# Last residual's weights split earlier into dead tiles, and the end of the program in another order

### What is the reference?

```python
x = layernorm(x + L0(x)); x = layernorm(x + L1(x)); x = layernorm(x + L2(x))   # L2: c1, c2
# L3
h  = relu(layer_norm(gat_conv(x, W1, heads=4), g1, be1)) + (x @ Wr1 + br1)      # 1024 wide; h1 = h
y  = layer_norm(gat_conv(h, W2, heads=1), g2, be2) + (h @ Wr2 + br2)            # 768 wide: g2 and r2
out = layernorm(x + y)
# gat_conv: h@W, logits from two dot products, masked softmax over the edges, alpha @ (h@W)
```

### What does the change do?

The four units of r2 are split at other times and into other places: unit 1 and unit 2 have their high parts in `att_c1` and `pair` (attention vectors of c1 and c2, dead by then), made during and behind the logits of c2; unit 3 and unit 0 have theirs in the two last places of the ring. VectorE has only unit 0 left to do in the last block. Both halves of r2 now use the same function, with three matmuls in the order high, low weights, low features. The two bias rows of r2 (`r2b`, `ln2b`) become one matmul of six rows, for which one more small load is made at the start. The aggregation of g2 comes after all 16 high products of r2's right half, not after three of its matmuls. In every layer norm the epsilon is added to the variance of the first half, scaled, so that no instruction stands between the aggregated variance and GpSimd's power. At the end the normalised g2 is added to x before r2's right half is, not behind it.

```diff
-LATE = [*range(U_V, U_V + 3), *range(U_WO, U_WO + 3), *range(U_G1, U_R1), *range(U_G2, U_END)]
+LATE = [*range(U_V, U_V + 3), *range(U_WO, U_WO + 3), *range(U_G1, U_R1), *range(U_R2 + 1, U_END),
+        *range(U_G2, U_R2), U_R2]
...
-    if U_G2 <= u < U_END:
+    if U_G2 <= u < U_R2:
         return (u - U_G2) * UNIT
+    if u in (U_R2, U_R2 + 3):
+        return (RING - 1 if u == U_R2 else RING - 2) * UNIT
...
+        def late_rounded(u, at, n):
+            if u in (U_R2 + 1, U_R2 + 2):
+                return (att_high if u == U_R2 + 1 else pair_high)[:, at:at + n]
+            return rounded(high_place(u) + at, n)
...
+                    sp.dma_start(row3[ROW_BASE[g] + 3:ROW_BASE[g] + 6, ROW_AT["r2b"][1]:ROW_AT["r2b"][1] + D],
+                                 scratch[:, ROW_LEN[0] + at:ROW_LEN[0] + at + D]).then_inc(sem("rows_ready"), 16)
...
-                pool.tensor_tensor(rstd[:, :], veps[:, :], mhalf[:, :], ALU.pow).then_inc(sem("ln_rstd"), 1)
+                pool.tensor_tensor(rstd[:, :], mv[:, 1:2], mhalf[:, :], ALU.pow).then_inc(sem("ln_rstd"), 1)
...
             def residual_rows(half):
-                add_row(A[2 + half], "r2b", half * HALF, HALF, start=half == 1, stop=False)
-                add_row(A[2 + half], "ln2b", half * HALF, HALF, stop=False)
-            second_residual(["high"])
+                g, at = ROW_AT["r2b"]
+                b = ROW_BASE[g]
+                pe.matmul(A[2 + half][:, 0:HALF], ones3[b:b + 6, :],
+                          row3[b:b + 6, at + half * HALF:at + (half + 1) * HALF], start=half == 1, stop=False)
+            second_residual(0, ["high"], range(6))
+            first_rows(A[0:2], "g2b", 0, HALF)
             logits(G[0], 1, "g2")
-            second_residual(["low"])
+            second_residual(0, ["high"], range(6, K3))
+            second_residual(0, ["low"])
             residual_rows(0)
             pe.matmul(A[2][:, 0:HALF], ident[:, :], x[:, 0:HALF], start=False, stop=True).then_inc(sem("r2_proj"), 1)
             residual_rows(1)
-            first_rows(A[0:2], "g2b", 0, HALF)
+            second_residual(1, ["high"], range(3))
             alpha_transposes(G[1], 1, "g2")
-            tail_products("high", range(3))
+            second_residual(1, ["high"], range(3, K3))
             pe.wait_ge(sem("conv_alphaT"), CONV["g2"] + 1)
             for i in range(2):
                 pe.wait_ge(sem("conv_h"), CONV_H["g2"] + i + 1)
                 pe.matmul(A[i][:, 0:HALF], alphaT4[:, 0, :], h_nat[:, i * HALF:(i + 1) * HALF],
                           start=False, stop=True).then_inc(sem("g2_agg"), 1)
-            tail_products("high", range(3, K3))
-            tail_products("low features")
-            tail_products("low weights").then_inc(sem("r2_proj"), 1)
+            second_residual(1, ["low"]).then_inc(sem("r2_proj"), 1)
...
             late_high(U_G1 + 3)
+            late_high(U_R2 + 1)
             copy_h(A[2:4], HALF, 0, "c2")
             raw_logits(1, "c2")
             exponentials(1, "c2")
+            late_high(U_R2 + 2)
             copy_alphaT(1, "c2")
             copy_h(A[2:4], HALF, 1, "c2")
+            late_high(U_R2 + 3)
...
-            act.wait_ge(sem("r1_proj"), 2)
-            for u in range(U_R2, U_END):
-                late_high(u)
+            late_high(U_R2)
...
-            def row_variance():
-                step(v.bn_aggr(mv[:, :], stats[:, :]))
-                v.tensor_scalar(veps[:, :], mv[:, 1:2], EPS, None, ALU.add).then_inc(sem("ln_var"), 1)
+            def half_stats(half, src, n):
+                step(v.bn_stats(stats[:, 6 * half:6 * half + 6], src))
+                if half == 0:
+                    step(v.tensor_scalar(stats[:, 2:3], stats[:, 2:3], n * EPS, None, ALU.add))
+            def row_variance(n):
+                v.bn_aggr(mv[:, :], stats[:, :]).then_inc(sem("ln_var"), 1)
+                v.wait_ge(sem("ln_var"), n + 1)
...
-            attention(1, "c2", False, in_logits=(U_G1 + 3,))
+            attention(1, "c2", False, in_logits=(U_G1 + 3, U_R2 + 1))
+            late_low(U_R2 + 2)
             block_end(A[0:2], "c2_agg", LAYERS + 2)
...
             low_copies(2 * LAYERS + 2, T, act_high, act_low, "act_high", "act_low")
+            late_low(U_R2 + 3)
...
             late_low(U_R2)
-            late_low(U_R2 + 1)
             terms_of(1, "g2", HALF)
-            attention(1, "g2", True, under_logits=lambda: tail_low(U_R2 + 2, 0, UNIT // 2))
-            tail_low(U_R2 + 2, UNIT // 2, UNIT)
-            tail_low(U_R2 + 3, 0, UNIT // 2)
-            tail_low(U_R2 + 3, UNIT // 2, UNIT)
+            attention(1, "g2", True)
...
             for half in range(2):
                 s = slice(half * HALF, (half + 1) * HALF)
-                v.wait_ge(sem("r2_proj"), half + 1)
-                if half == 1:
-                    step(v.tensor_tensor(x[:, s], A[3][:, 0:HALF], x[:, s], ALU.add))
+                if half == 0:
+                    v.wait_ge(sem("r2_proj"), 1)
                 step(v.scalar_tensor_tensor(x[:, s], norm[:, s], rstd[:, 0:1],
                                             x[:, s] if half == 1 else A[2][:, 0:HALF], ALU.mult, ALU.add))
-                step(v.bn_stats(stats[:, 6 * half:6 * half + 6], x[:, s]))
+                if half == 1:
+                    v.wait_ge(sem("r2_proj"), 2)
+                    step(v.tensor_tensor(x[:, s], A[3][:, 0:HALF], x[:, s], ALU.add))
+                half_stats(half, x[:, s], D)
```

More of the change, by code:

```diff
@@ L67 @@
 POOL_LOWS = [U_G2 + 2, U_G2 + 3]
-TAIL_LOWS = [(U_R2 + 2, 0), (U_R2 + 2, UNIT // 2), (U_R2 + 3, 0), (U_R2 + 3, UNIT // 2)]
-LATE = [*range(U_V, U_V + 3), *range(U_WO, U_WO + 3), *range(U_G1, U_R1), *range(U_G2, U_END)]
+LATE = [*range(U_V, U_V + 3), *range(U_WO, U_WO + 3), *range(U_G1, U_R1), *range(U_R2 + 1, U_END),
+        *range(U_G2, U_R2), U_R2]
 def low_signal(u):
@@ L75, in low_signal @@
         return "pool_late_low", POOL_LOWS.index(u) + 1
-    assert u not in (U_R2 + 2, U_R2 + 3)
     return "late_low", [v for v in LATE if v not in POOL_LOWS].index(u) + 1
@@ L183, in gnn_kernel @@
         h_nat = sb("h_nat", [P, D3])
-        pair = sb("pair", [P, 2, D])
+        pair, (pair_high,) = sb_under("pair", [P, 2, D], [("pair_high", [P, 2 * D], F32R)])
+        att_c1, (att_high,) = sb_under("att_c1", [P, 2 * D], [("att_high", [P, 2 * D], F32R)])
         agg_full = pair[:, 0, :].rearrange("p (k n) -> p k n", k=KC)
@@ L188, in gnn_kernel @@
         mv = sb("mv", [P, 2])
-        veps = sb("veps", [P, 1])
         mhalf = sb("mhalf", [P, 1])
@@ L237, in gnn_kernel @@
         V0 = 12 * P
-        att = {"c1": sb("att_c1", [P, 2 * D])[:, :], "c2": pair[:, :, :].rearrange("p a n -> p (a n)")[:, 0:2 * D],
+        att = {"c1": att_c1[:, :], "c2": pair[:, :, :].rearrange("p a n -> p (a n)")[:, 0:2 * D],
                "g1": part(V0, 2 * D3), "g2": part(V0 + 2 * D3, 2 * D)}
@@ L310, in _ @@
                                      ).then_inc(sem("rows_ready"), 16)
+                    g, at = ROW_AT["ln2b"]
+                    sp.dma_start(row3[ROW_BASE[g] + 3:ROW_BASE[g] + 6, ROW_AT["r2b"][1]:ROW_AT["r2b"][1] + D],
+                                 scratch[:, ROW_LEN[0] + at:ROW_LEN[0] + at + D]).then_inc(sem("rows_ready"), 16)
             sp.dma_start(blk[:, :], blk_in).then_inc(sem("blk_in"), 16)
@@ L422, in _ @@
                 pool.tensor_tensor(rounded(place(u), UNIT), ring[:, place(u):place(u) + UNIT],
-                                   rounded(high_place(u), UNIT).bitcast(F32), ALU.subtract
+                                   late_rounded(u, 0, UNIT).bitcast(F32), ALU.subtract
                                    ).then_inc(sem("pool_late_low"), 1)
@@ L489, in late_products @@
                         u = u0 + b // UNIT
-                        wh, wl = high_place(u) + b % UNIT, place(u) + b % UNIT
+                        wh, wl = late_rounded(u, b % UNIT, w), place(u) + b % UNIT
                         if ready is not None:
@@ L498, in late_products @@
                                 layer_unit(LAYERS, u % REGION)
-                            pe.matmul(bank_[:, 0:w], high[:, k, :], rounded(wh, w),
+                            pe.matmul(bank_[:, 0:w], high[:, k, :], wh,
                                       start=(k == 0 and not after_rows), stop=False)
@@ L502, in late_products @@
                         else:
-                            mm = pe.matmul(bank_[:, 0:w], low[:, k, :], rounded(wh, w), start=False,
+                            mm = pe.matmul(bank_[:, 0:w], low[:, k, :], wh, start=False,
                                            stop=(stop and k == chunks - 1))
@@ L600, in _ @@
             keep_warm(T[0], W_ROWS)
-            pe.wait_ge(sem("rows_ready"), 32)
+            pe.wait_ge(sem("rows_ready"), 48)
             for half in range(2):
@@ L956, in _, with second_residual @@
                               ).then_inc(sem("g2_proj"), 1)
[L958 to L975, removed]
-            def residual_rows(half):
```

(35 more changed lines are left out.)

### What does the profiler show before the change?

The page is one execution under the profiler, slowest core; times in us unless marked ns, Lnnn a source line. Parts: engine busy times, 40 slices in busy tenths (PEclk is TensorE's granted clock), DMA queues, the critical chain, the costliest instruction groups (busy, mean ns, idle before and its releaser), DMA issues.

```text
span 255.6 us, 3564 instructions
## 1 busy us (share of the span) xinstructions
PE 237.8 (93%) x1318; PEld 189.9 (74%) x1328; DVE 201.6 (79%) x419; ACT 136.0 (53%) x206; POOL 35.5 (14%) x34
## 2 busy tenths in 40 slices
PE   7999989997999999999997999899999999999990
PEld 4587888787969996885884969675565578899770
DVE  0967999869986998799997788859842538979894
ACT  3155595767983799315563654972232215867100
POOL 4000000650065006500000000000000000092000
PEclk9999999999999999999997999999999999999997
DMA  7999999881988399999729545017063006600001
GB/s 266 405 342 363 421 412 408 332 341 33 383 339 297 104 364 422 412 404 386 324 92 420 231 150 222 0 56 296 0 246 124 0 3 235 258 3 0 1 0 62
DMA packets 12573, 58.52 MB, mean 229 GB/s; under 512 B 2630, under 2 KB 3078, under 8 KB 12422
## 3 DMA queue, kind: packets, MB, share of 16 engines
q1 hardware_dynamic: 12556, 58.30, 59.1%
HBM read 57.82 MB, written 0.47 MB: 228 GB/s over the span
## 4 chain that ended last, share of the span: by engine, by line
PE 58%; DVE 27%; issue 6%; ACT 5%; POOL 2%; POOLq 0%; DVEq 0%
PE bank L461 10%; PE bank L643 5%; PE bank L631 5%; PE bank L633 5%; DVE lows L1307 5%; PE bank L499 4%; DVE nodes L1454 3%; PE bank L501 3%; PE bank L434 3%; PE bank L503 3%; PE bank L891 3%; DVE highs L1486 3%; POOL rstd L404 2%; DVE norm L1365 2%; DVE lows L1486 1%
## 5 line engine op out<-in xcount | busy, mean ns | idle before, releaser
L1307 DVE TENSOR_TENSOR lows<-ring,highs 128x1536 fp32r<-128x1536 f32 x24 | 48.9, 2069 | 1.2 <-ACT highs L1015 1.1
L1015 ACT CAST highs<-ring 128x1536 fp32r<-128x1536 f32 x30 | 42.4, 1481 | 5.0 <-DMA ring<-in_stream 5.0
L631 PE MATMUL bank<-highs,act_parts 128*128 128x384 f32 x108 | 37.2, 345 | 2.4 <-DVE lows L1307 2.4
L633 PE MATMUL bank<-lows,act_parts 128*128 128x384 f32 x108 | 36.5, 338 | 0.0
L404 POOL TENSOR_TENSOR rstd<-veps,mhalf 128x1 f32<-128x1 f32 x9 | 4.9, 550 | 205.6 <-DVE veps L1357 205.6
L434 PE MATMUL bank<-warm 128*128 128x512 bf16 x86 | 24.3, 417 | 2.2 <-POOL warm L385 1.3
L461 PE MATMUL bank<-ring,actT 128*128 128x384 f32 x72 | 24.9, 497 | 0.0
L1078 ACT CAST lows<-ring 128x1536 fp32r<-128x1536 f32 x14 | 20.1, 1485 | 7.3 <-PE bank L503 5.3
L631 PEld LDWEIGHTS bank<-highs,act_parts 128*128 128x128 f32 x108 | 20.3, 188 | 3.7 <-DVE lows L1307 3.4
L410 POOL TENSOR_TENSOR lows<-ring,highs 128x1536 fp32r<-128x1536 f32 x6 | 20.8, 3472 | 10.4 <-DVE act_parts L1425 5.5
L461 PEld LDWEIGHTS bank<-ring,actT 128*128 128x128 f32 x72 | 13.8, 196 | 9.1 <-issue 1.1
(11 more groups left out here) (245 smaller groups left out, 463.4 us busy)
## 6 DMA issues: line engine op xcount, KB each, us to landing
ring<-in_stream SPq DMA_DIRECT2D x65, 768.0 KB, 7.1
ring<-in_edge SPq DMA_DIRECT2D x2, 768.0 KB, 8.2
region<-in_att SPq DMA_DIRECT2D x1, 1024.0 KB, 4.6
att_c<-in_att SPq DMA_DIRECT2D x1, 768.0 KB, 14.4
pair<-in_att SPq DMA_DIRECT2D x1, 768.0 KB, 9.1
region<-in_att SPq DMA_DIRECT2D x1, 768.0 KB, 6.5
ring<-in_edge SPq DMA_DIRECT2D x1, 640.0 KB, 10.8
x<-in_x SPq DMA_DIRECT2D x1, 384.0 KB, 3.1
```

The costliest lines, as they stand in the source:

```text
L631: pe.matmul(bank_[:, 0:HALF], high, highs_r[:, b:b + HALF], start=False, stop=True, skip_group_check=True)
L633: mm = pe.matmul(bank_[:, 0:HALF], high, lows_r[:, b:b + HALF], start=False, stop=True, skip_group_check=True)
L1015: act.copy(highs_r[:, u], ring[:, u]).then_inc(sem("weight_high"), 1)
L1307: v.tensor_tensor(lows_r[:, u], ring[:, u], highs_r[:, u].bitcast(F32), ALU.subtract).then_inc(sem("weight_low"), 1)
```

### How long did it take before?

| | before |
|---|---|
| measured runs, median (lowest to highest) | 256.78 us (256.15 to 257.0) |
| the profiled execution: time, span | 257.43 us, 255.6 us |
| granted TensorE clock, mean | 0.988 of full |
| TensorE busy | 237.8 us (93% of the span) |
| VectorE busy | 201.6 us (79%) |
| ScalarE busy | 136.0 us (53%) |
| GpSimd busy | 35.5 us (14%) |
| chain that ended last | TensorE 58%, VectorE 27%, issue 6%, ScalarE 5%, GpSimd 2% |

### What was predicted before the run?

The prediction took the chain behind the g2 aggregation to set the end, not r2 on TensorE. It summed 256.78 + 1.2 (longer tail) - 0.9 (layer norms) = 257.1 us, between 256.0 and 258.2 us.

### Did it help?

Slower: a run takes 0.80% more time than it did.

The changed kernel took 258.59 us in the median of 13 runs (256.47 to 259.9), the kernel before 256.15 us in 13 runs beside it (255.32 to 257.64). The ratio is 1.0080, with a 95% interval of 1.0051 to 1.0109: slower by about 2.05 us (0.8%), between 1.3 and 2.8 us. The two medians by themselves lie 2.44 us apart; the text goes by the ratio and its interval, here and in the experiments. The profiled execution after took 258.93 us with a span of 257.1 us, 1.5 us more than before in both; in both the time is 1.8 us above the span.

A forecast was written before the change was run, and what follows sets the result against it.

The forecast's parts named there:

- Which chain sets the end: Last block: the chain behind the g2 aggregation sets the end; an earlier end of r2 is worth at most 0.35 us.
- How far the aggregation moves: TensorE, last block: 13 more matmuls ahead, about 2.3 us, less 0.4 and 0.2 us; g2 aggregation about +1.7 us.
- The chain behind it: From g2 aggregation to last power: 0.35 us wait goes, epsilon leaves twice, added instruction costs about 0.2 us; about -0.5 us.
- the tail: End of the last block, the aggregation's move and the chain following it taken together: 1.2 us longer.
- VectorE's freed time: Last block: the VectorE time freed by moving splits away isn't on the path, so no gain was counted.
- The gain of the layer norms: Ahead of the last block's end: shorter path to the power, up to 0.24 us a norm, 0.9 us taken in all.
- The moved splits at no price: Splits moved to c2 and g1 should fit in idle time of ScalarE and VectorE, costing nothing.
- The likeliest case: Whole kernel: 257.1 us, no change that counts; within 0.3% was given chance 0.46.
- the way to a slower end: Norms' gain swallowed by fillers and waits for split weights, only the longer tail left: 258.0 us; slower had chance 0.32.

### Why the time rose, and what of the forecast held

The main cause is the place of the g2 aggregation (the attention weights times the projected features of the last convolution) in TensorE's program. The change put it behind all 16 high-part matmuls of the right half of r2, the last residual. In the trace it started at 245.97 us instead of 244.15, and what ends the program follows it: statistics, GpSimd's power -1/2 of the variance, scaling, sum, and the last layer norm. With the aggregation, and the transposes of the attention weights ahead of it, put back in the changed kernel, the time was 255.81 us, 0.9983 of the kernel before (0.9947 to 1.0019), against 1.0080 for the whole change. With the aggregation made late in the kernel before, and nothing else, the ratio was 1.0053 (1.0016 to 1.0090). Both directions agree: this one move carries the loss, as far as intervals of some 0.9 us to either side can tell.

- **Which chain sets the end: right.** The forecast said that the chain behind the aggregation does, and that an earlier end of r2 on TensorE would be worth 0.35 us at most. In the changed kernel r2's right half was done at 248.81 us, before at 249.33, and VectorE took it up at 251.71 us without waiting for it. TensorE finished its products earlier, and the kernel became slower.
- **How far the aggregation moves: right, a little short.** The forecast was +1.7 us, from 13 more matmuls less two row matmuls and a shorter wait; the trace has +1.82 us.
- **The chain behind it: right in sign, near in size, but by other terms.** From the aggregation to the last power it was forecast to be 0.5 us shorter, and went from 7.61 to 7.21 us. The terms given, 0.35 us of wait for r2 and twice 0.24 us of epsilon less 0.2 us for the added instruction, make 0.63 us, not 0.5. In the trace the wait went, but the epsilon cost some 0.08 us on balance. The added instruction stands in both norms of the tail, not in the last alone, and costs 0.15 us at the first (statistics to aggregated variance 1.24 us before, 1.39 after) and 0.19 us at the last. Of the instruction taken out came 0.07 us at the first (aggregated variance to the first sum 1.49 us before, 1.42 after), where VectorE's own scaling ended at 249.58 us, behind the power (249.04 us), and 0.19 us at the last. What made up for it had been put at nothing, as the forecast held VectorE's freed time to be off the path: the splits no longer lay ahead of the statistics, which began 0.84 us after the start of the aggregation instead of 1.01, a gain of 0.17 us (they also began 0.84 us after it in both kernels with the aggregation moved, where VectorE was free by then). That the sum came near is luck. Together the tail was to grow by 1.2 us; the last power moved by 1.42 us, from 251.76 to 253.18.
- **The gain of the layer norms: wrong, and this is the step that failed.** The forecast took 0.9 us, ahead of the tail, for taking the epsilon instruction out of the path to the power, up to 0.24 us a norm, its duration with its signalling. From the aggregated variance to the normalising, the norm behind the 12-head attention gave 0.11 us (1.06 to 0.95 us), since the hand-overs on both sides of the power became longer. At the norm behind the first block VectorE works without a gap, and the added instruction ate the gain: the normalising started at 151.82 us, before at 151.80. TensorE's waits for the norms, from which the 0.9 us was to come, went from 1.4 us to 1.3 us in all. Of 0.21 us at the power of g1's norm, 0.02 us was left when TensorE began the low-features products of g2 (233.60 to 233.58); where the rest went isn't shown. Alone in the kernel before, the shorter norms measured 1.0010 (0.9979 to 1.0041), which excludes the 0.9965 that 0.9 us would be.
- **The moved splits at no price: right.** Of r2's four units of weights, unit 1 and unit 2 fitted into c2, the convolution ahead of the last block: VectorE's second one ended at 195.08 + 1.76 = 196.84 us, and its next sum still waited for TensorE until 197.43 us (before 197.53). Unit 3 came at 204.72 us, in the first part of the last block, so that VectorE split two units there and not unit 0 alone; the power of g1's norm came no later for it (223.84 against 224.05 us). Of the time freed at the end, the 0.17 us at the statistics is all that shows. The alphas (attention weights) of g2 were done 0.56 us earlier (242.64 to 242.08 us), but TensorE transposed them 0.64 us later than before (243.45 to 244.09), as its program had other products first. The Trainium skill states that matmuls start and complete in program order (PSUM — Partial Sum Buffer, section "Engine vs sequencer instructions"). By that rule an early input helps nothing behind other products; the trace agrees, with 2.01 us between the alphas' end and their transpose.

The likeliest case was thus put at no change (257.1 us, +0.3), where +2.05 us was measured. The sum of the tail alone, without the gain of the norms, was named as the way to a slower end, at 258.0 us; that is the way it went, and further. The measured median, 258.59 us, is 0.4 us above the upper end of the range given (258.2 us); on the 256.78 us from which the forecast started, the interval of the change makes 258.1 to 259.6 us.

Between the measured 2.05 us and the 1.5 us of the two profiled executions there is a rest of 0.5 us; the interval of 1.3 to 2.8 us holds both. It may come from a mixture: executions of one kernel differ in their mean granted TensorE clock. Of the changed kernel's 13 runs, 8 had a clock of 0.984 to 0.988 and a mean of 258.8 us, and 5 had 0.990 to 0.993 and 257.4 us. Of 29 later runs of the kernel before, 11 had 0.987 to 0.989 and 257.3 us, and 18 had 0.993 to 0.997 and 255.4 us. So the loss is there at either clock, 1.5 and 2.0 us. By these runs the larger share of low clocks in the changed kernel is worth some 0.4 us more, by an estimate from the 1.9 us between the two groups before. Whether that share is chance isn't shown.

### What carries over to other kernels?

Where a program ends in a chain over several engines, look for the last matmul that feeds that chain and try it early in TensorE's order; products that are only added at the end can stand behind it, as long as they are done before the sum that takes them. An instruction taken off a path across engines is worth the difference of start to start over the whole hand-over (here 0.11 us), not its own duration with its signalling (0.24 us). And an input that is ready earlier for an engine that works in program order helps little unless that order is changed to use it.

### What was not expected of the hardware?

One stretch of TensorE ran at two speeds in different executions. These are the busy times by stretch of the kernel before and of that with the shorter norms alone (stretch; duration, then busy time and count of TensorE, its weight loads, VectorE, ScalarE, GpSimd; granted clock, DMA share, GB/s):

```profile
137.00:142.00 5.00, 5.00 (x28) 3.92 (x27) 2.42 (x9) 1.29 (x3) 0.00 (x0) 0.66 1.02 420
```

```profile
137.00:142.00 5.00, 4.68 (x36) 4.22 (x35) 3.57 (x10) 2.20 (x5) 0.00 (x0) 1.00 1.02 422
```

The same four filler matmuls in it, kernel before:

```profile
135.96 0.66 PE L742 MATMUL bank<-ident,region 128*128 128x128 f32 x4 [1.81 <-ACT region L1107]
...
137.05 1.89 PE L434 MATMUL bank<-warm 128*128 128x512 bf16 x4
```

and with the shorter norms alone:

```profile
135.50 0.66 PE L741 MATMUL bank<-ident,region 128*128 128x128 f32 x4 [1.76 <-ACT region L1106]
...
136.59 1.04 PE L433 MATMUL bank<-warm 128*128 128x512 bf16 x4
```

Both had waited some 1.8 us for ScalarE just ahead; in one the clock then fell and the four took 1.89 us, in the other it stayed full and they took 1.04 us. The Trainium skill names two levels of this clock, 1.2 and 2.4 GHz (TensorE: Matmul & The Clock Gate, section "What's actually happening"). By that, the mean of 0.66 is a mixture of the two; the trace agrees in that the same four matmuls took 1.8 times as long. From the third layer's power to that of the next norm it makes 54.24 us (96.98 to 151.22) against 52.79 us (96.45 to 149.24). The profiles before, after and with the aggregation put back have the fall, the two other experiments don't, and the kernel with the late aggregation alone is the same program as the one before up to the last block. In that kernel the stretch took 52.67 us. So the fall belongs to an execution and not to the change: the same program had it in one and not in another. It costs some 1.5 us, the size of the effect studied here, and single times of these kernels can't be compared.
